# Attention scores and row maxima in 32-row quadrants of TensorE, with shared two-bank PSUM slots

### What does this kernel compute?

```python
q = (x @ Wq).reshape(b, t, 2 * H, HD).transpose(0, 2, 1, 3) * scaling   # H = 16, HD = 8
k = (x @ Wk).reshape(b, t, 2 * H, HD).transpose(0, 2, 1, 3)
v = (x @ Wv).reshape(b, t, H, 2 * HD).transpose(0, 2, 1, 3)
scores = jnp.einsum('bhqd,bhkd->bhqk', q, k)
causal = jnp.triu(jnp.full((t, t), -jnp.inf, dtype=jnp.float32), 1)
aw = jax.nn.softmax((scores + causal).astype(jnp.float32), axis=-1)
aw = aw.reshape(b, H, 2, t, t)
aw = aw[:, :, 0] - lam * aw[:, :, 1]
attn = jnp.einsum('bhqk,bhkd->bhqd', aw, v)
attn = attn * jax.lax.rsqrt(jnp.mean(attn * attn, axis=-1, keepdims=True) + 1e-05)
attn = attn * (1.0 - LAMBDA_INIT)
...
x = x + attn @ Wo
...
# layernorm, router (top 2 of 16 experts), and per expert relu(x w_up)^2 w_down,
# plus a shared expert of width 512; computed for all tokens and weighted
```

### What does the change do?

Loops over steps become straight code. q and k of a step now share a layout: subheads b = 0, 1 of a head pair g lie in the row quadrants 64 * (i % 2) + 32 * b of step i, the two g beside one another, so that a matmul uses 24 or 26 rows of one quadrant. Scores and maxima are both computed in five units of two banks, one bank per b, and take three two-bank slots in one strict order, in which they alternate; maxima run three steps ahead instead of two. VectorE reduces two banks with one instruction (two for units 3 and 4). The split of the maxima and the factor lambda move from VectorE to GpSimd. Rings of q and k hold six steps instead of four; the experts' act_h and act_l get memory of their own. The first mix for the experts takes slots too.

```diff
+def load_kq(sp, D, K, S, i):
+
+    rows, at = 3 * D.HD, i // 2 % (D.RING // 2)
+    for ring, src in ((K.q_ring, S.q), (K.k_ring, S.k)):
+        for b in range(2):
+            p = 64 * (i % 2) + 32 * b
+            sp.dma_start(ring[p:p + rows, at].bitcast(F32),
+                         src[i, b::2].rearrange("g r c t -> (r c) g t").bitcast(F32)
+                         ).then_inc(K.kq_loaded[i % D.RING], 16)
+
+
+def load_v(sp, K, S, i):
+
+    j = i % len(K.v_loaded)
+    sp.dma_start(K.v_ring[:, j].rearrange("p t h w -> p (t h w)"), S.v[i]).then_inc(K.v_loaded[j], 16)
+
+
+STEP_LOADS = 4
...
-        made["ps_s"] = st.enter_context(nc.psum_tensor("ps_s", [P, 2, 2, 512], F32))
-        banks("ps_m", 2)
-        made["ps_t"] = made["ps_x"] = made["ps_m"]
+        tensor("neg_max", [P, 2, TB, 2, 2])
+        tensor("neg_max2", [P, 2, TB, 2, 2, 2], F32R)
+        made["slots"] = [st.enter_context(nc.psum_tensor(f"ps_slot{k}", [P, 2, 512], F32)) for k in range(SLOTS)]
...
-        def chunk(u):
-            if u < 2:
-                return [(n, 2 * u + n, 0, 0) for n in range(2)]
-            if u < 4:
-                return [(n, 2 * (u - 2) + n, kb, col) for n in range(2) for kb, col in ((1, 0), (3, 384))]
-            return [(s // 2, s, 2, 256 * (s % 2)) for s in range(SH)]
-
-        CHUNKS = 5
-        WEIGHT_ROUNDS = NX // RING
-
-        FILLS = [(3, [s]) for s in range(SH)] + [(2, [s]) for s in range(SH)] + [(1, [0, 1]), (1, [2, 3])] \
-            + [(0, list(range(SH)))]
-        NF = len(FILLS)
+        order = [("m", i, n) for i in range(AHEAD) for n in range(UNITS)]
+        for i in range(STEPS):
+            for n in range(UNITS):
+                order.append(("s", i, n))
+                if i + AHEAD < STEPS:
+                    order.append(("m", i + AHEAD, n))
+                if i == MIX0 + 2 and n == 2:
+                    order.append(("heads", 0, 0))
+                if i == MIX0 + 2 and n == 4:
+                    order.append(("project", 0, 0))
+        order.append(("rows", 0, 0))
+        at = {unit: k for k, unit in enumerate(order)}
+
+        def slot(kind, i, n):
+            return M.slots[at[kind, i, n] % SLOTS]
+
+        def wait_slot(pe, kind, i, n):
+
+            k = at[kind, i, n] - SLOTS
+            if k < 0:
+                return
+            kind, i, n = order[k]
+            if kind == "s":
+                pe.wait_ge(M.exp_done, UNITS * i + n + 1)
+            elif kind == "m":
+                pe.wait_ge(M.m_reduced, UNITS * i + n + 1)
+            elif kind == "heads":
+                pe.wait_ge(K.aTl_ready, KC)
+            else:
+                pe.wait_ge(K.dve_step, 2 + 2)
+
+        def pair_of(kind, i, n):
+            return [slot(kind, i, n)[:, b, :] for b in range(2)]
+
+        def ring_rows(ring, i, b, g, n, first, count):
+            p = 64 * (i % 2) + 32 * b
+            return ring[p:p + n, i // 2 % (RING // 2), g, first:first + count]
...
+            for i in range(2):
+                load_max(i)
+            for i in range(STEPS):
+                if i + VRING - 1 < STEPS:
+                    if i >= 1:
+                        sp.wait_ge(M.pv_stage, 3 * i)
+                    load_v(sp, K, S, i + VRING - 1)
+                if i < NX:
+                    load_weights(i)
+                if i + 2 < STEPS:
+                    load_max(i + 2)
+                if i + RING < STEPS:
+                    sp.wait_ge(M.s_filled, UNITS * (i + 1))
+                    load_kq(sp, D, K, S, i + RING)
+                if i < D.B - STORED_EARLY:
+                    store_parts(sp, D, K, S, STORED_EARLY + i)
+                if i == RING - 3:
+                    sp.wait_ge(K.parts_stored, PARTS_STORED * D.B)
+            for b in range(D.B):
+                sp.dma_start(K.x_sb[:, b * TB:(b + 1) * TB, :], S.x[b].rearrange("(t p) e -> p t e", p=P)
+                             ).then_inc(K.x_loaded[b], 16)
...
+            def halves(i):
+
+                pool.wait_ge(M.m_reduced, UNITS * (i + 1))
+                if i >= 2:
+                    pool.wait_ge(M.m_turned, i - 1)
+                pool.tensor_copy(M.neg_max2[:, i % 2, :, :, 0, :], M.neg_max[:, i % 2]).then_inc(M.halves_step, 1)
+                pool.wait_ge(M.halves_step, i + 1)
+                pool.tensor_tensor(M.neg_max2[:, i % 2, :, :, 1, :], M.neg_max[:, i % 2],
+                                   M.neg_max2[:, i % 2, :, :, 0, :].bitcast(F32), ALU.subtract
+                                   ).then_inc(M.max_halves, 1)
...
+            halves(0)
+            halves(1)
+            pool.wait_ge(M.lam_step, 2)
+            for i in range(STEPS):
+                if i + 2 < STEPS:
+                    halves(i + 2)
+                if i >= 2:
+                    mix(i - 2)
+                cut_first(i)
+                if i < NX:
+                    split_low(i)
+                cut_middle(i)
+                cut_last(i)
+                if i == MIX0:
                     square(pool, D, K, M, 0)
-            mix(STEPS - 1, RING - 1)
+            mix(STEPS - 2)
+            mix(STEPS - 1)
...
+            copy_max(0)
+            copy_max(1)
+            for i in range(STEPS):
+                exp(i, 0)
+                exp(i, 1)
+                if i >= 1:
+                    copy_pv(i - 1)
+                exp(i, 2)
+                if i + 2 < STEPS:
+                    copy_max(i + 2)
+                exp(i, 3)
+                if i == MIX0 + 1:
+                    head_spread(act, D, K, M, 0)
+                if i == MIX0 + 2:
+                    heads_high(act, D, K, pair_of("heads", 0, 0), 0)
+                exp(i, 4)
+                if i < NX:
+                    split_high(i)
...
+            def reduce(i, n):
+                dve.wait_ge(M.m_filled, UNITS * i + n + 1)
+                if n == 0 and i >= 2:
+                    dve.wait_ge(M.max_halves, i - 1)
+                ps, out = slot("m", i, n), M.neg_max[:, i % 2]
+                if n < 2:
+                    dve.tensor_reduce(out[:, 3, :, n], ps[:, :, :], AX.X, ALU.max, negate=True
+                                      ).then_inc(M.m_reduced, 1)
+                elif n == 2:
+                    dve.tensor_reduce(out[:, 1], ps[:, :, :].rearrange("p b (g k) -> p b g k", g=2),
+                                      AX.X, ALU.max, negate=True).then_inc(M.m_reduced, 1)
+                else:
+                    dve.tensor_reduce(out[:, 2, :, n - 3], ps[:, :, 0:3 * P], AX.X, ALU.max, negate=True)
+                    dve.tensor_reduce(out[:, 0, :, n - 3], ps[:, :, 3 * P:], AX.X, ALU.max, negate=True
+                                      ).then_inc(M.m_reduced, 1)
+
...
+            def scores(i, n):
+
+                wait_slot(pe, "s", i, n)
+                if n == 0:
+                    pe.wait_ge(m_loaded[i % RING], 64 * (i // RING + 1))
+                ps, rows = slot("s", i, n), 3 * HD + 2
+
+                def block_of(kb, g, col):
+                    for b in range(2):
+                        ins = pe.matmul(ps[:, b, col:col + T - kb * P], ring_rows(K.k_ring, i, b, g, rows, kb * P, P),
+                                        ring_rows(K.q_ring, i, b, g, rows, kb * P, T - kb * P), start=True, stop=True)
+                    return ins
+                if n < 2:
+                    ins = block_of(0, n, 0)
+                elif n < 4:
+                    block_of(1, n - 2, 0)
+                    ins = block_of(3, n - 2, 3 * P)
+                else:
+                    block_of(2, 0, 0)
+                    ins = block_of(2, 1, 2 * P)
                 ins.then_inc(M.s_filled, 1)
...
+            def maxima(i, n):
+
+                if n == 0:
+                    pe.wait_ge(K.kq_loaded[i % RING], 16 * STEP_LOADS * (i // RING + 1))
+                wait_slot(pe, "m", i, n)
+                ps, rows = slot("m", i, n), 3 * HD
+
+                def block_of(tile, g, col, start):
+                    for b in range(2):
+                        pe.matmul(ps[:, b, col:col + (tile + 1) * P],
+                                  ring_rows(K.q_ring, i, b, g, rows, tile * P, P),
+                                  ring_rows(K.k_ring, i, b, g, rows, 0, (tile + 1) * P), start=start, stop=False)
+                if n < 2:
+                    block_of(3, n, 0, True)
+                elif n == 2:
+                    block_of(1, 0, 0, True)
+                    block_of(1, 1, 2 * P, False)
+                else:
+                    block_of(2, n - 3, 0, True)
+                    block_of(0, n - 3, 3 * P, False)
+                tiles = ps[:, :, :].rearrange("p b (k q) -> p b k q", q=P)
+                for b in range(2):
+                    diagonal = tiles[:, b, 3:4] if n < 2 else tiles[:, b, 1:4:2] if n == 2 else tiles[:, b, 2:4]
+                    ins = pe.matmul(diagonal, K.ident_b[:, :], K.mask_b[:, 0:1 if n < 2 else 2, :],
+                                    start=False, stop=True)
```

(269 more changed lines are left out.)

255 lines of the change are left out of this document (96 added, 159 removed).

### Where does the old version spend its time?

How to read it: one execution, slowest core, us unless ns; L and a number is a source line. 1 busy time by engine, 2 the same in 40 slices (tenths; PEclk the granted TensorE clock), 3 DMA queues, 4 the chain that set the end, 5 groups by cost and what they waited for, 6 DMA issues and landing times. The chain is left out here.

```text
span 758.6 us, 13727 instructions
## 1 busy us (share of the span) xinstructions
PE 679.7 (90%) x4059; PEld 473.5 (62%) x4091; DVE 515.0 (68%) x989; ACT 352.0 (46%) x511; POOL 279.9 (37%) x373
## 2 busy tenths in 40 slices
PE   2988998999999999999999866889898879897996
PEld 1874654665666566666665544666676667676774
DVE  5845664777777777777777435678577768666765
ACT  2441453665666566555556632334433434343342
POOL 9100133444444444333334353234233333242442
PEclk9995798999999999999999998899999999999999
DMA  5463384222212221211111101521231114211530
GB/s 167 161 216 111 99 314 139 59 67 74 74 54 72 74 71 54 60 47 43 38 50 59 57 1 35 93 69 29 57 98 55 43 33 107 69 41 27 127 97 29
DMA packets 50117, 60.14 MB, mean 79 GB/s; under 512 B 6224, under 2 KB 29280, under 8 KB 50080
## 3 DMA queue, kind: packets, MB, share of 16 engines
q1 hardware_dynamic: 48416, 58.64, 27.0%
q10 hardware_dynamic: 1664, 1.07, 0.5%
HBM read 42.12 MB, written 17.04 MB: 78 GB/s over the span
## 5 line engine op out<-in xcount | busy, mean ns | idle before, releaser
L844 DVE TENSOR_REDUCE attend_neg_max<-attend_ps_m 128x1 f32<-128x512 f32 (+3 forms) x352 | 220.5, 640 | 105.5 <-PE attend_ps_m L946 96.6
L780 ACT ACTIVATE attend_probs<-ps_s 128x1024 f32<-128x1024 f32 x160 | 161.4, 1022 | 135.1 <-PE ps_s L930 135.1
L719 POOL TENSOR_SCALAR_AFFINE_SELECT attend_probs<-attend_probs 128x512 f32<-128x512 f32 x128 | 80.0, 637 | 256.8 <-ACT attend_probs L780 256.8
L942 PE MATMUL attend_ps_m<-k_ring,q_ring 96*128 96x256 f32 (+3 forms) x512 | 168.1, 385 | 6.8 <-DVEq L835 5.4
L1178 POOL TENSOR_TENSOR experts_act<-experts_relu,experts_weight 128x512 f32<-128x512 f32 x64 | 85.6, 1338 | 149.4 <-ACT experts_relu L1244 125.8
L1118 DVE TENSOR_TENSOR k_ring<-experts_act,k_ring 128x512 fp32r<-128x512 f32 x76 | 85.5, 1125 | 71.3 <-ACT k_ring L1250 68.4
L942 PEld LDWEIGHTS attend_ps_m<-k_ring,q_ring 96*128 96x128 f32 x512 | 88.1, 197 | 72.9 <-issue 42.9
L930 PE MATMUL ps_s<-q_ring,k_ring 128*128 128x384 f32 (+3 forms) x512 | 123.0, 353 | 5.7 <-issue 5.3
L1244 ACT ACTIVATE experts_relu<-experts_ps_h 128x512 f32<-128x512 f32 x80 | 47.8, 598 | 140.9 <-PE experts_ps_h L89 140.9
L968 PE MATMUL attend_ps_pv<-attend_probs,v_ring 128*17 128x512 f32 (+3 forms) x1024 | 93.9, 440 | 1.7 <-POOL attend_probs L719 1.6
L930 PEld LDWEIGHTS ps_s<-q_ring,k_ring 128*128 128x128 f32 x512 | 79.5, 197 | 10.5 <-issue 7.5
(11 more groups left out here) (173 smaller groups left out, 854.1 us busy)
## 6 DMA issues: line engine op xcount, KB each, us to landing
experts_weight<-comb_rows SPq DMA_DIRECT2D x64, 256.0 KB, 3.3
k_ring<-k_halves SPq DMA_DIRECT2D x32, 192.0 KB
q_ring<-q_halves SPq DMA_DIRECT2D x128, 48.0 KB
q_halves<-ffn_h SPq DMA_DIRECT2D x8, 512.0 KB, 4.2
k_halves<-ffn_h SPq DMA_DIRECT2D x8, 512.0 KB, 4.6
values<-v_stage SPq DMA_DIRECT2D x4, 544.0 KB, 6.0
v_ring<-values SPq DMA_DIRECT2D x32, 68.0 KB, 1.8
q_halves<-ffn_l SPq DMA_DIRECT2D x8, 256.0 KB, 3.4
```

The source lines that it names most:

```text
L719: pool.affine_select(out=view, in_=view, pattern=[[0, SH], [1, P]], compare_op=ALU.is_ge, fill=0.0, base=0, channel_multiplier=-1).then_in ...
L780: act.activation(M.probs[:, u], M.ps_s[:, parity], ACT.Exp).then_inc(M.exp_done, 1)
L844: dve.tensor_reduce(M.neg_max[:, tile, heads[0]:heads[-1] + 1], M.ps_m[(NF * j + f) % 2][:, 0:len(heads) * (tile + 1) * P] .rearrange("p ( ...
L942: pe.matmul(ps[:, n * n_k:(n + 1) * n_k], K.q_ring[0:3 * ROWS, j, s, tile * P:(tile + 1) * P], K.k_ring[0:3 * ROWS, j, 0:n_k], start=n == ...
```

### How long did it take before?

| what | value |
|---|---|
| time before, median of 3 | 762.53 us (758.28 to 764.25) |
| profiled execution, span | 758.6 us |
| TensorE matmul busy | 679.7 us (90%) |
| TensorE weight load busy | 473.5 us (62%) |
| VectorE busy | 515.0 us (68%) |
| ScalarE busy | 352.0 us (46%) |
| GpSimd busy | 279.9 us (37%) |
| mean DMA rate | 79 GB/s |

### Did it help?

Slower: a run takes 1.8% more time than it did.

The kernel after took 775.77 us (median of 4, 771.21 to 776.48) against 762.13 us before: a ratio of 1.018, interval 1.013 to 1.023. It is slower, by 1.8%; 695 us were forecast.

What follows compares the result with a forecast made beforehand. The prediction took TensorE as the limit of the attention stage. Pairing saves 2.2 x 32 = 70 us, a third step of maxima ahead of the first scores gives 3 us back: 695 us against 762, range 665 to 732 us.

Steps and rivals of the forecast that it cites:

- masks, values and transposes: TensorE's other work in an attention step, taken to stay as it was while score and maxima matmuls get cheaper.
- the splitting operations: Two operations (0.36 us) moved from VectorE to GpSimd; with fewer reductions VectorE falls from 7.95 to about 7.0 us per step.
- The strongest way to the other side: Row quadrants take turns and three shared slots add waits of about 0.7 us per step: 785 us; slower by over 1%: 0.05.
- The weaker way: TensorE's granted clock falls because fewer rows work; no size or chance of its own; slower by over 1% in all: 0.05.
- The forecast step: One attention step after the change, taken as 8.6 us against 10.85 before.
- Pairing: Score and maxima matmuls side by side in two row quadrants: could halve 6.2 us per step, taken as 2.2 us off.

### Why was the prediction wrong?

**The main cause.** The change also moved one GpSimd operation, which makes the low half of the expert weights, from behind the cuts to between the first and the middle cuts. It needs a cast that ScalarE makes behind the last exponential of the step. So in the first 20 of the 32 steps the cuts of the diagonal blocks came late, and the products with the values waited for them, in the step read from the trace with TensorE idle for 2.23 us. That step took 12.83 us instead of 8.55. With that operation put back behind the cuts and nothing else touched, the kernel took 694.1 us instead of 775.8. The 20 steps account for it: from the first low half to the last the trace shows 252.8 us with the operation in the middle and 176.1 us with it behind the cuts, which is 76.7 of the 82 us.

**How the loss divides.** With the order kept and TensorE given ten matmuls of zeros in the gap, the kernel took 735.4 us with the clock at 1.0. About 40 us were therefore the clock, which was 0.73 in this stretch and slowed all of TensorE's other work, and about 41 us the wait itself. The Trainium skill ("TensorE: Matmul & The Clock Gate", Part 1) says that the gate sets the clock by how busy the array has been lately. The traces agree here: the gap filled brings 1.0 where the gap open gave 0.73. They do not agree everywhere, as the clock with all pairs in one quadrant shows further down.

**The step that failed.** The prediction said of masks, values and transposes that they "are as they were". In size they were; in time the value products were not, as their input was held back by GpSimd, an engine that had time to spare (busy for 26.16 of 60 us before). The prediction took the splitting operations off VectorE and gave them to GpSimd, but it made no sum for GpSimd and put a wait on its order at nothing, without a reason. The diff shows that order: the low half stands between `cut_first` and `cut_middle`. What the runs showed in its place is 2.23 us of TensorE idle in a step and the clock at 0.73, together 82 us. The profile before had a warning: TensorE was busy practically all of that stage, so it had no idle time in which to absorb a delay. In the kernel before, the same move alone took the time from 759.6 to 891.1 us.

**The strongest way to the other side was the wrong one.** The prediction gave 785 us for row quadrants that take turns. That is near the measured time, by chance: pairs ran side by side. Two score matmuls of 512 columns took 0.50 us together. With both matmuls of every pair put into one quadrant, on top of the mended order, they took 0.73 us and a step at the full clock went from 8.55 to 9.56 us. The Trainium skill ("TensorE: Matmul & The Clock Gate", Part 3) says that matmuls on distinct row groups run concurrently; this agrees.

**The weaker way, a clock that falls because fewer rows work, did not make this result.** With the order mended, the narrow pairs kept 1.0 in the middle of the stage. In the kernel before, whose scores and maxima use 128 and 96 rows, the moved operation brought the clock to the same 0.73. But with the pairs in one quadrant the clock fell with TensorE at 10.00 of 10 us in the records. A low clock beside nearly full records is not peculiar to few rows, though: the kernel before, in its first maxima, had TensorE busy for 19.20 of 20 us at 0.50, with 96 rows:

```profile
60.00:80.00 20.00, 19.20 (x58) 11.99 (x60) 13.66 (x24) 2.06 (x3) 0.00 (x0) 0.50 0.17 51
```

What the clock follows in these stretches stays open; "busy" in a row of the profile is not all of it.

**What was right, and what was mis-sized.** The forecast step was 8.6 us and the forecast time 695; without the misplaced operation they are 8.55 and 694.1. The terms are less good than the sum, and that the sum fits is in part luck. Pairing was put at 2.2 us per step and is worth 1.0 at the full clock. The other 1.3 us of 10.85 - 8.55 come from the rest of the change: scores that run side by side with the maxima of three steps later, in the other two quadrants; fewer and wider reductions; work moved off VectorE; the shared slots; the longer lead. The trace shows the first of these (a pair of scores and a pair of maxima, started 0.01 us apart, were done in 0.51 us), and the prediction did not name it. No run gives it or any of the others a price.

### What carries over to other kernels?

When a rewrite touches an engine's list of work, go down the new order of every in-order engine, the idle ones too, and ask of each entry what it waits for and who waits for what stands behind it. An operation that depends on the end of a step does not belong ahead of work that the limiting engine needs. And price a gap on TensorE twice: here the waiting cost 41 us and the clock that fell with it another 40.

### What did the runs show of the hardware?

- Ten matmuls of zeros per step, put into a gap of 2.2 us on TensorE, took the kernel from 775.8 to 735.4 us. The wait that made the gap stayed; the clock went from 0.73 to 1.0 between 200 and 260 us.
- Row quadrants work side by side: four matmuls of 24 or 26 rows and 512 columns, each in a quadrant of its own, were done in 0.51 us at the full clock. Two of them in two quadrants took 0.50 us, two in one quadrant 0.73.
- In the kernel in which both matmuls of each pair of 24 or 26 rows lay in one quadrant, the clock stood at 0.50 with TensorE at 10.00 of 10 us busy, and at other times at 1.00 with 9.84 of 10 us busy and the same kind of work. The same shapes in pairs, in 8.55 us per step, kept 1.0 from 140 to 320 us. What decides between the two levels is open.
